# Register values loaded for one item at a time, and destination rows spread for two items by one transfer, in a kernel of four graph layers

## What was changed

Each engine now loads three values for one item, into one of six sets of three registers (before: eight values for two items, into one of four sets). The first item's load moves into the set-up of a stage; the load for the next item stands behind an operation of the current one: behind the products in the edge sums, the q product and the spread of the maxima on TensorE, behind the one-hots on VectorE in the edge sums and the attention sum, behind the maximum over the turned tiles on VectorE in the scores (there four items ahead), and behind the weighing on ScalarE. The destination rows of two items are spread by one transfer of 256 KB (before: 128 KB for each item), with four semaphores where there were eight.

```diff
--- before.py
+++ after.py
@@ -428,18 +428,20 @@
 class ItemRegisters:
 
 
-    SETS = 4
+    SETS = 6
+    FIELDS = 3
 
     def __init__(self, eng, m, stage):
         self.eng, self.m = eng, m
-        self.sets = [[eng.alloc_register(f"{stage}_item{b}_{r}") for r in range(8)] for b in range(self.SETS)]
+        self.sets = [[eng.alloc_register(f"{stage}_item{b}_{r}") for r in range(self.FIELDS)] for b in range(self.SETS)]
+        self.load(0)
 
     def load(self, i):
-        if i % 2 == 0 and i < ITEMS:
-            self.eng.load(self.sets[i // 2 % self.SETS], self.m.items[0:1, i:i + 2, :].rearrange("p i f -> p (i f)"))
+        if i < ITEMS:
+            self.eng.load(self.sets[i % self.SETS], self.m.items[0:1, i, 0:self.FIELDS])
 
     def take(self, i, field, least, most):
-        return self.eng.snap(self.sets[i // 2 % self.SETS][i % 2 * 4 + field], min_val=least, max_val=most)
+        return self.eng.snap(self.sets[i % self.SETS][field], min_val=least, max_val=most)
 
     def slot(self, i):
         return self.take(i, I_SLOT, 0, 2 * RING - 2)
@@ -493,11 +495,13 @@
 def spread_rows(act, nc, m, dst_bc, i, used, loaded):
 
 
+    if i % 2:
+        return
     k = i % SPREADS
     if i >= SPREADS:
-        act.wait_ge(used, i - SPREADS + 1)
-    nc.scalar.dma_start(dst_bc[:, k, :], m.dst_rows[i * 2 * P:(i + 1) * 2 * P]
-                        .rearrange("(o n) -> o n", o=1).to_broadcast([P, 2 * P])).then_inc(loaded[k], 16)
+        act.wait_ge(used, i - SPREADS + 2)
+    nc.scalar.dma_start(dst_bc[:, k:k + 2, :].rearrange("p i n -> p (i n)"), m.dst_rows[i * 2 * P:(i + 2) * 2 * P]
+                        .rearrange("(o n) -> o n", o=1).to_broadcast([P, 4 * P])).then_inc(loaded[k // 2], 16)
 
 
 class ItemColumns:
@@ -623,7 +627,6 @@
             regs = ItemRegisters(pe, m, stage)
             for i in range(ITEMS):
                 k = i % UNROLL
-                regs.load(i)
                 slot = regs.slot(i)
                 pe.wait_ge(onehot_ready, i + 1)
                 pe.wait_ge(added, i + 1)
@@ -632,6 +635,7 @@
                     mm = pe.matmul(bank(m, k, 0, width), m.onehot[:, 2 * k + j, :], window(m.g, slot + j, 0, width),
                                    start=(j == 0), stop=(j == 1))
                 mm.then_inc(multiplied, 1)
+                regs.load(i + 1)
             regs.free()
 
         @block.vector
@@ -691,7 +695,7 @@
         (spread_ready, q_spread, multiplied, scored, masked_ready, masked_turned, reduced, maxed, zeroed) = sems(
             ctx, nc, "score", "spread_ready", "q_spread", "multiplied", "scored", "masked_ready", "masked_turned",
             "reduced", "maxed", "zeroed")
-        loaded = sems(ctx, nc, "score", *(f"loaded{k}" for k in range(SPREADS)))
+        loaded = sems(ctx, nc, "score", *(f"loaded{k}" for k in range(SPREADS // 2)))
         block = ctx.enter_context(nc.Block())
 
         @block.sync
@@ -755,7 +759,7 @@
             def masks(i):
                 if i >= 2:
                     dve.wait_ge(q_spread, i - 1)
-                dve.wait_ge(loaded[i % SPREADS], 16 * (i // SPREADS + 1))
+                dve.wait_ge(loaded[i % SPREADS // 2], 16 * (i // SPREADS + 1))
                 nc.vector.tensor_scalar(onehot_t[:, i % 2, :], dst_bc[:, i % SPREADS, :], m.rowid[:, :], None,
                                         ALU.is_equal).then_inc(spread_ready, 1)
                 if i >= UNROLL:
@@ -783,14 +787,16 @@
                 dve.wait_ge(maxed, i + 1)
                 both = m.ps[:, 4 + 2 * b:6 + 2 * b, :].rearrange("p j (h e) -> p h j e", h=HEADS)
                 nc.vector.tensor_reduce(tmax[:, i % UNROLL, :], both, AX.XY, ALU.max).then_inc(reduced, 1)
+                regs.load(i + 4)
                 dve.wait_ge(reduced, i + 3)
                 dve.wait_ge(maxed, i + UNROLL)
                 nc.vector.tensor_tensor(mx, mx, tmax[:, i % UNROLL, :], ALU.max).then_inc(maxed, 1)
 
             for i in range(ITEMS + 3):
-                regs.load(i)
                 if i < ITEMS:
                     masks(i)
+                if i < 3:
+                    regs.load(i + 1)
                 if 1 <= i <= ITEMS:
                     scores(i - 1)
                 if i >= 3:
@@ -812,7 +818,7 @@
         (spread_ready, onehot_ready, max_spread, diff_ready, exp_ready, by_act, by_dve, multiplied, added) = sems(
             ctx, nc, "sum", "spread_ready", "onehot_ready", "max_spread", "diff_ready", "exp_ready",
             "by_act", "by_dve", "multiplied", "added")
-        loaded = sems(ctx, nc, "sum", *(f"loaded{k}" for k in range(SPREADS)))
+        loaded = sems(ctx, nc, "sum", *(f"loaded{k}" for k in range(SPREADS // 2)))
         block = ctx.enter_context(nc.Block())
 
         ACT_HEADS = (2, 3)
```

## What the kernel has to compute

```python
# layer 0: relation-typed messages; layer 1: plain messages; layer 3: two rounds of normalised messages
agg = segment_sum(h_all[src, rel_type] * weight, dst, n)
agg = segment_sum((x @ M)[src], dst, n)
agg = segment_sum(norm[:, None] * (x @ W[l])[src], dst, n)      # l = 0, 1, with self loops
# layer 2: attention over edges, 4 heads of 64
score = sum(q_att[etype, dst] * k[src], -1) * (relation_pri[etype] / 8)
m     = segment_max(score, dst, n)
ex    = exp(score - m[dst])
denom = segment_sum(ex, dst, n)
agg   = segment_sum((ex / denom[dst])[..., None] * v_msg[etype, src], dst, n)
```

## Baseline

| | |
|---|---|
| Time, median of 3 runs (us) | 5093.27 (5092.84 to 5094.46) |
| The profiled execution's own time (us) | 5087.13 |
| Its span (us) | 5085.3 |
| Mean granted TensorE clock, share of full speed | 0.803 |
| Busy: TensorE, its weight loads | 3500.8 us (69%), 2222.1 us (44%) |
| Busy: VectorE, ScalarE, GpSimd | 2351.1 us (46%), 1162.8 us (23%), 2609.4 us (51%) |
| DMA over the span | 521.11 MB, 102 GB/s |

### Profiler output for the unedited kernel

One profiled execution on the slowest core, in us unless ns is written; L12 is line 12 of the kernel. 1 busy time (PEld: TensorE's weight loads), 2 busy tenths in 40 slices (PEclk: granted clock), 3 DMA queues, 4 the chain that ended last, 5 costly groups with the idle time before them and its releaser, 6 DMA issues. The chain is left out here.

```text
span 5085.3 us, 64508 instructions
## 1 busy us (share of the span) xinstructions
PE 3500.8 (69%) x11424; PEld 2222.1 (44%) x11424; DVE 2351.1 (46%) x6824; ACT 1162.8 (23%) x3533; POOL 2609.4 (51%) x2745
## 2 busy tenths in 40 slices
PE   7999266656666399966665666988885666666664
PEld 3444144434444244444444444666643444344442
DVE  8100144453333423267777777555564333433335
ACT  2333000001000022245555555444421000010000
POOL 3777677733777200053333332776600777627774
PEclk9999577778777699988888787667688777787776
DMA  4333233322333333242233222555500333313332
GB/s 148 148 146 141 67 105 106 105 65 75 106 105 105 86 132 132 119 134 85 81 84 86 83 84 61 157 153 143 143 17 31 105 106 105 90 61 106 105 105 83
DMA packets 241240, 521.11 MB, mean 102 GB/s; under 512 B 68452, under 2 KB 152838, under 8 KB 227910
## 3 DMA queue, kind: packets, MB, share of 16 engines
q0 software_dynamic: 125120, 309.27, 21.3%
q1 hardware_dynamic: 52002, 150.90, 7.7%
q10 hardware_dynamic: 63844, 57.93, 4.3%
HBM read 385.05 MB, written 132.82 MB: 102 GB/s over the span
## 5 line engine op out<-in xcount | busy, mean ns | idle before, releaser
L466 POOL DMA_INDIRECT gcn_edges_g<-table,rows_i x782 | 740.0, 946 | 603.3 <-ACTq L598 365.8
L632 PE MATMUL ps<-gcn_edges_g,gcn_edges_onehot 128*128 x1760 | 659.0, 526 | 338.1 <-DVE gcn_edges_onehot L659 198.9
L466 POOL DMA_INDIRECT score_g<-table8k,rows_i x391 | 369.7, 946 | 1007.6 <-POOLq L1101 487.6
L632 PEld LDWEIGHTS ps<-gcn_edges_g,gcn_edges_onehot 128*128 128x128 f32 x1760 | 418.1, 256 | 578.9 <-issue 515.1
L741 ACT ACTIVATE masked<-off,scores 128x128 f32<-128x128 bf16 x1760 | 537.8, 388 | 434.4 <-DVE scores L776 434.4
L667 DVE TENSOR_TENSOR acc<-acc,ps 128x256 f32 (+1 forms) x880 | 368.4, 419 | 532.7 <-PE ps L632 529.7
L466 POOL DMA_INDIRECT sum_g<-table8v,rows_i x391 | 378.7, 969 | 230.9 <-issue 111.2
L466 POOL DMA_INDIRECT conv_edges_g<-table,rows_i x391 | 370.2, 947 | 242.4 <-POOLq L973 123.7
L724 PE MATMUL ps<-ident,masked 128*128 128x128 f32 x1760 | 300.5, 326 | 260.3 <-ACT masked L741 259.5
L194 POOL DMA_INDIRECT records<-rec,slots x391 | 375.9, 961 | 194.7 <-issue 125.3
L246 PE MATMUL ps<-w,xt 128*128 128x512 f32 x1000 | 438.3, 597 | 20.1 <-ACT xt L214 20.1
(11 more groups left out here) (203 smaller groups left out, 4303.9 us busy)
## 6 DMA issues: line engine op xcount, KB each, us to landing
table<-tb SPq DMA_DIRECT2D x50, 1280.0 KB, 4.5
score_dst_bc<-dst_rows ACTq DMA_DIRECT2D x220, 128.0 KB, 3.0
sum_dst_bc<-dst_rows ACTq DMA_DIRECT2D x220, 128.0 KB, 3.1
table8k<-tb SPq DMA_DIRECT2D x25, 1024.0 KB, 3.9
table8v<-tb SPq DMA_DIRECT2D x25, 1024.0 KB, 4.5
gcn_edges_g<-table,rows_i POOLq DMA_INDIRECT x782, 2.7
table<-gcn_tb SPq DMA_DIRECT2D x50, 128.0 KB, 1.7
records<-rec,slots POOLq DMA_INDIRECT x391
```

The costliest lines, as they stand in the source:

```text
L466: pool.indirect_dma_start(out=m.g[:, 2 * (p % RING) + j, 0:D], out_offset=None, in_=table, in_offset=bass.IndirectOffsetOnAxis(ap=m.rows_i ...
L632: mm = pe.matmul(bank(m, k, 0, width), m.onehot[:, 2 * k + j, :], window(m.g, slot + j, 0, width), start=(j == 0), stop=(j == 1))
```

## Timing with the edit

New time over old: 0.9457, so faster.

| | before | after |
|---|---|---|
| Time, median (us) | 5091.62 | 4814.65 |
| Ratio, 95% interval | | 0.9457 (0.9446 to 0.9467) |
| Span of the profiled execution (us) | 5085.3 | 4811.6 |
| Mean granted TensorE clock | 0.803 | 0.839 |

The change saves 277 us, 5.4%.

What follows compares the result with a forecast made beforehand. The prediction held edge sums bound by GpSimd's gathers, scores by VectorE's holes from register loads, and the attention sum by a nearly full TensorE. Savings of 155 + 20 + 8 = 183 us off 5093 gave 4910 us, range 4860 to 4985.

Steps and rivals of the forecast that it cites:

- 155 us in the scores: Attention scores: removing VectorE's idle time before row masks, 0.91 us an item or 199 us, was counted as 155 us saved.
- 20 in the sum: Attention sum: TensorE's shorter waits for row masks were to save perhaps 20 us.
- 8 in the edge sums: Four edge sums, bound by GpSimd's gathers at about 480 us each: 8 us saved together, from the stages' ends.
- a ring of other engines: Scores: masked copies, turns, q product, multiplication and reduction may close at 3.7 us an item, leaving 145 us saved.
- the 60 read in the sum: Attention sum: TensorE's 47.5 us of row-mask waits in 174 items, scaled to 60 us over 220 items.
- the gathers' floor and TensorE's own work: Attention sum: GpSimd's gathers and a nearly full TensorE were to leave perhaps 20 us of 60 us as gain.
- The load's price: Register loads: if cost goes by the value, three take about 0.7 us and vanish under the scores' 1.2 us maximum.
- The rival on the slower side: Loads cost 1.8 us whatever their width; the sum loses about 1 us x 220, scores save 66: 5245 us; slower 0.03.

## Review

### Why the forecast was right in direction and too small

**The main cause.** Each load of eight values held up an engine's instructions in every second item. On VectorE that left a hole, idle time between two operations, of 1.8 us; on TensorE one of 1.1 to 1.2 us, seen with VectorE's loads alone changed; and the two lay beside each other. The change splits the load into loads of three values, which cost 0.22 us a value, and puts them beside operations whose result the engine would wait for anyway. With the loads of these two engines changed and all else as before the kernel took 4813.27 us (ratio 0.9462), as with the whole change (4814.65 us, 0.9457). With the transfer alone the ratio was 0.9999.

**The steps that failed.** The forecast added up 155 us in the scores, 20 in the sum and 8 in the edge sums; the stages gave 200.8, 64.5 and 8.4. Both misses are deductions: 44 us were taken off in the scores for a ring of other engines, and 40 off the 60 read in the sum for the gathers and TensorE's work. Neither limit was there at that price once the loads were gone.

**The edge sums: right.** The prediction gave them 8 us, since GpSimd's gathers bound them; they gave 8.4 us. VectorE's holes stood there too (1.5 us before every second item's one-hots in the relation sum's timeline), and were free. That 8 and 8.4 lie so close is luck: the 8 was an allowance read from no row, and with the transfer alone changed the same lengths came out 2.3 us shorter.

**The scores: right in the mechanism, 155 us forecast, 201 measured.** The prediction read 0.91 us of idle time an item before the row masks, worth 199 us, and took off 44 us. Its reason was a ring: from VectorE's multiplication over ScalarE's masked copies and TensorE's turns (the transposes of the masked scores) and q product back to VectorE, which might close at 3.7 us an item. The failed step is that deduction. The scores now take 755.4 / 219 = 3.45 us an item, which is the 3.46 us that VectorE needed without its hole, and in 600 us it waits 0.5 us before its multiplications:

```profile
L776 DVE TENSOR_TENSOR prod<-score_g,ps 128x512 f32<-128x512 f32 x174 | 118.0, 678 | 0.5
```

The ring's terms had been taken from rows at a lower granted clock than the stage has after the change. The turns took 186.8 / 137 = 1.36 us an item and the q product 193.5 / 138 = 1.40 us at a granted clock of 0.83; after, they take 189.7 / 174 = 1.09 and 179.0 / 174 = 1.03 us at 1.00. In the prediction's own sum, where the ring serves two items, that takes 0.32 us off 3.7, about 3.4 us an item by this estimate and just below VectorE's 3.46. Windows of the scores, 2300 to 2800 us, before and after (length, then PE, PEld, DVE, ACT and POOL busy with their instructions, granted clock, DMA share, GB/s):

```profile
2300.00:2800.00 500.00, 300.79 (x1375) 221.15 (x1373) 375.72 (x803) 279.11 (x914) 192.87 (x204) 0.83 0.30 84
```
```profile
2300.00:2800.00 500.00, 283.32 (x1736) 217.78 (x1734) 473.93 (x1014) 354.00 (x1159) 244.57 (x258) 1.00 0.36 106
```

**What the prediction did not see: the ring was real, and TensorE's own load stood in it.** It named one hole, VectorE's. With VectorE's loads alone changed the scores lost only 51 us, and VectorE waited 146.9 us for the q product, which TensorE began late behind its own load of eight values; with TensorE's loads alone changed they lost 3 us. With both changed they lost 201 us. Two holes in the same item hide each other, so the shares of one part at a time do not add up, and the row with the idle time named only the one that ended last. By the prediction's own reason alone the scores would have given 51 us and not 155. TensorE's clock has a share in the 146.9 us: behind holes of like length (1.21 and 1.12 us) VectorE waited 0.60 us where TensorE was granted 1.00 and 1.62 us where it was granted 0.50. Over the scores the granted clock was 0.82 with VectorE's loads alone changed and 1.00 with both; what the clock makes of the wait by itself was not separated.

**The sum: 20 us forecast, 64.5 measured, as large a part of the miss as the scores.** The prediction counted 60 us of TensorE's waits for row masks and cut them to 20, since "the gathers' floor and TensorE's own work" would leave no more. That cut is the failed step here. The floor was judged too near. GpSimd's gathers took 527.5 us from first to last start before and 497.6 after, and they ran 37.9 us ahead of the last weighing before (3682.0 to 3719.9) and 4.1 after: 30 us and 34 us make the gain. Only now does the stage run at the pace of its gathers. TensorE's "own work" was again priced at a lower granted clock: its weighted product took 565 ns before and takes 499 ns after, at 0.68 and 0.79 over the gathers.

VectorE's loads are what counts here: alone they brought the sum to 498.5 us. Their hole stood before the sum's row masks too, 137.7 us in 174 items before (3100 to 3600 us) and none after (3000 to 3400 us):

```profile
L890 DVE TENSOR_SCALAR onehot_t<-sum_dst_bc,rowid 128x256 f32<-128x256 f32 x174 | 63.6, 366 | 137.7 <-issue 134.1 <-DMA sum_dst_bc<-dst_rows 3.6
```
```profile
L896 DVE TENSOR_SCALAR onehot_t<-sum_dst_bc,rowid 128x256 f32<-128x256 f32 x177 | 64.4, 364 | 0.0
```

By which way the hole lengthened the stage is not shown whole. With VectorE's loads alone changed TensorE still waited 36.8 us for row masks (3105 to 3596 us; 47.8 us from 3160 to 3680 us before), and yet the sum lost 60 us; its weighted product took 517 ns at a granted clock of 0.75, and 569 ns at 0.68 before. So that the 60 us of waits lie near the 64.5 us gained does not prove that reading, and the shares of the hole and of the clock were not separated.

**The load's price: right.** The prediction supposed about 0.7 us for three values, if a load costs by the value; with three values at the old place the hole was 0.71 us, beside 1.81 us for eight. The rival on the slower side, a cost that does not depend on the width, is refuted by that. The Trainium skill, "Runtime: NRT & Kernel Launch", section "Instruction fetch mechanics", gives about 200 ns a register for TENSOR_LOAD, and speaks there of register loads that the runtime injects; for this kernel's own loads the measured 0.22 us a value agrees.

**Place and width are two gains.** Eight values at the new places took 4883.53 us, three values at the old place 4967.86 us, both changes 4814.65 us. The place does most of it in the scores, where 1.2 us of reduction cover the load (173 of 201 us), the width in the sum, where only 0.5 us of one-hots do: there three values bring 60 of 64 us without the move, and eight with the move 18. That a load runs beside the operation issued ahead of it is what the Trainium skill, "Perfetto Trace Analysis", section "DVE / Act Engine Instruction", would make one expect: the sequencer is ready for the next instruction once it has pushed one into the queue. The trace agrees, with 0.0 us before the row mask in the changed kernel.

**The transfer:** nothing was counted for it, and nothing came.

### What to carry to other kernels

Loads of registers have no rows of their own: read them as "issue", or as a wait for something long done, before the first operation behind them, in every second item here, and look for the same hole on every engine that takes the same items, because the smaller one is hidden until the larger is gone. Load no more values than the item uses, and put the load behind an operation that is longer than the load and whose result is waited for anyway. When a ring of other engines is to limit a gain, work it out at either level of TensorE's clock: here the turns and the q product fell from 2.76 to 2.12 us an item as the granted clock rose from 0.83 to 1.00.

### What was not expected of the hardware

TensorE's granted clock in the scores rose from 0.83 to 1.00, that is to 2.4 GHz throughout, though more work passed in the same 500 us (1736 matrix operations for 1375): its busy time fell, 300.8 to 283.3 us. With VectorE's loads alone it stood at 0.80, with 329.6 us busy. In the sum it rose from 0.68 (3160 to 3680 us) to 0.79 (2958 to 3449 us). Which of the engine's stretches, idle or busy, brought the lower level was not tried. Nor was it tried whether the scores would reach 3.45 us an item at a lower granted clock: the three kernels whose scores took 754.7, 755.4 and 783.6 us had 1.00, 1.00 and 0.98 there, and all the others 0.83 or less.
